# GpSimd makes the rests of the last layer's gelu outputs, with a new place for every stage

### Which function is being tuned?

```python
def _L0_ffn_ref(x, W1, B1, W2, B2, LN_G, LN_B):
    def _block(x, w1, b1, w2, b2):
        h = jax.nn.gelu(jnp.einsum('bsd,hd->bsh', x, w1) + b1, approximate=False)   # hidden 1024
        return jnp.einsum('bsh,dh->bsd', h, w2) + b2 + x
    for i in range(6):
        x = _block(x, W1[i], B1[i], W2[i], B2[i])
        if i < 5:
            x = _layernorm(x, LN_G[i], LN_B[i])
    return x

def _L0_attn_ref(hidden_states, W_in, conv_w, conv_b, A, D, dt_bias, norm_w, W_out):
    zxbcdt = hidden_states @ W_in                     # z 4096, x 4096, B and C 128 each, dt 64
    ...
    xbc = _causal_conv1d(xbc, conv_w, conv_b)         # 4 taps, then silu
    dt = softplus(dt + dt_bias)
    y = _ssd(x, dt, A, Bm, Cm, 128) + D[None, None, :, None] * x
    yg = y * _silu(z)
    yn = yg * rsqrt(mean(yg * yg) + 1e-05) * norm_w
    return yn @ W_out

xn = _layernorm(x)
out = x + _L0_attn_ref(xn, ...) + _L0_ffn_ref(xn, ...)
```

### Which lines change?

The function h_lo, which makes the rests of the gelu outputs in the last layer, moves from VectorE's program to GpSimd's; its wait, its operation and its size stay. Nearly all entries of the three tables change, so the order of the stages on every engine and in the DMA queue changes, but no stage is added or dropped. Of the tables the diff shows the entries that the prediction speaks of or that stand next to them; the other entries change in the same manner.

```diff
...
 PAIR_AT = {
-    "outputs": [43, 45, 48, 50, 53, 61, 63, 64, 102, 103, 106, 109, 112, 114, 122, 124],
-    "output_rows": [51, 52, 56, 57, 62, 82, 88, 89, 108, 111, 113, 116, 118, 123, 127, 131],
-    "silu_z": [2, 6, 12, 15, 21, 28, 31, 34, 69, 73, 81, 83, 87, 91, 98, 104],
-    "square": [47, 54, 57, 62, 65, 77, 80, 93, 115, 121, 126, 128, 131, 133, 136, 138],
-    "scale_o": [27, 31, 32, 38, 39, 53, 64, 69, 72, 76, 83, 89, 92, 95, 97, 100],
-    "add_squares": [33, 41, 42, 47, 54, 68, 75, 78, 85, 91, 94, 96, 99, 101, 102, 103],
...
+    "outputs": [44, 46, 49, 51, 53, 58, 63, 64, 102, 104, 106, 109, 112, 113, 123, 124],
+    "output_rows": [50, 52, 55, 57, 59, 79, 88, 100, 110, 111, 115, 117, 118, 125, 127, 128],
+    "silu_z": [4, 6, 9, 19, 23, 28, 31, 36, 72, 76, 80, 83, 88, 91, 96, 102],
+    "square": [47, 51, 54, 58, 67, 75, 100, 105, 114, 116, 118, 124, 130, 135, 136, 138],
+    "scale_o": [28, 29, 33, 38, 39, 45, 54, 57, 74, 75, 81, 84, 92, 96, 97, 101],
+    "add_squares": [34, 37, 43, 47, 49, 63, 77, 80, 83, 85, 87, 91, 98, 100, 103, 105],
...
 ONCE_AT = {
-    "silu_bc": 10,
-    "copy_steps": 7,
-    "step_rows": 7,
-    "fold_squares": 116,
...
+    "silu_bc": 2,
+    "copy_steps": 12,
+    "step_rows": 14,
+    "fold_squares": 114,
...
 MLP_AT = {
-    "w2_hi1": [None, None, None, None, None, 75],
-    "w2_lo1": [None, None, None, None, None, 79],
-    "h_hi0": [None, None, None, None, None, 108],
-    "h_hi1": [None, None, None, None, None, 112],
-    "h_hi2": [None, None, None, None, None, 114],
-    "h_lo0": [None, None, None, None, None, 113],
-    "h_lo1": [None, None, None, None, None, 115],
-    "h_lo2": [None, None, None, None, None, 117],
-    "residual": [16, 26, 49, 82, 104, None],
-    "w1_lo1": [None, 8, 24, 50, 74, 93],
-    "first0": [None, 17, 37, 59, 94, 119],
-    "first1": [None, 18, 39, 60, 97, 120],
-    "first2": [None, 19, 40, 69, 98, 125],
-    "first3": [None, 20, 41, 73, 100, 126],
-    "second0": [3, 23, 44, 67, 104, 128],
-    "second1": [4, 24, 46, 71, 105, 129],
-    "second2": [5, 25, 47, 76, 107, 132],
-    "second3": [6, 26, 49, 79, 110, 133],
...
+    "w2_hi1": [None, None, None, None, None, 102],
+    "w2_lo1": [None, None, None, None, None, 95],
+    "h_hi0": [None, None, None, None, None, 109],
+    "h_hi1": [None, None, None, None, None, 110],
+    "h_hi2": [None, None, None, None, None, 113],
+    "h_lo0": [None, None, None, None, None, 102],
+    "h_lo1": [None, None, None, None, None, 104],
+    "h_lo2": [None, None, None, None, None, 106],
+    "residual": [11, 27, 60, 78, 107, None],
+    "w1_lo1": [None, 7, 23, 44, 72, 94],
+    "first0": [None, 17, 38, 61, 92, 119],
+    "first1": [None, 18, 39, 62, 96, 120],
+    "first2": [None, 19, 40, 70, 98, 122],
+    "first3": [None, 20, 43, 72, 99, 131],
+    "second0": [3, 22, 42, 67, 103, 126],
+    "second1": [4, 24, 45, 68, 105, 129],
+    "second2": [5, 25, 47, 75, 107, 132],
+    "second3": [6, 26, 48, 78, 108, 133],
...
@@ -497,6 +497,12 @@
                 pool.tensor_tensor(w2lo[:, l % 2, m], w2raw[:, l % 2, m], w2hi[:, m].bitcast(F32),
                                    ALU.subtract).then_inc(w2_split[i], 1)
 
+            def h_lo(l, i):
+                m = slice(2 * i, 2 * i + 2)
+                pool.wait_ge(h_hi_done, TILES // 2 * SPLIT.index(l) + i + 1)
+                pool.tensor_tensor(hlo[:, m], h[:, m], hhi[:, m].bitcast(F32),
+                                  ALU.subtract).then_inc(h_split, 1)
+
             def add_squares(q):
                 pool.wait_ge(sq_done, q + 1)
                 if q == 0:
@@ -578,6 +584,12 @@
                     w2_lo(l, 0)
                 if (l := mlp_block("w2_lo1", at)) is not None:
                     w2_lo(l, 1)
+                if (l := mlp_block("h_lo0", at)) is not None:
+                    h_lo(l, 0)
+                if (l := mlp_block("h_lo1", at)) is not None:
+                    h_lo(l, 1)
+                if (l := mlp_block("h_lo2", at)) is not None:
+                    h_lo(l, 2)
 
             for at in places:
                 mlp(at)
@@ -1044,12 +1056,6 @@
                     dve.wait_ge(second_done, KH * SPLIT[n - 1] + 2 * i + 2)
                 dve.tensor_copy(hhi[:, m], h[:, m]).then_inc(h_hi_done, 1)
 
-            def h_lo(l, i):
-                m = slice(2 * i, 2 * i + 2)
-                dve.wait_ge(h_hi_done, TILES // 2 * SPLIT.index(l) + i + 1)
-                dve.tensor_tensor(hlo[:, m], h[:, m], hhi[:, m].bitcast(F32),
-                                  ALU.subtract).then_inc(h_split, 1)
-
             def conv_tap(dst, src, p0, k):
                 return dve.scalar_tensor_tensor(dst[:, k:TOK], src[:, 0:TOK - k],
                                                 par[:, p0 + TAPS - 1 - k:p0 + TAPS - k], dst[:, k:TOK],
@@ -1206,16 +1212,10 @@
                     w2_hi(l, 1)
                 if (l := mlp_block("h_hi0", at)) is not None:
                     h_hi(l, 0)
-                if (l := mlp_block("h_lo0", at)) is not None:
-                    h_lo(l, 0)
                 if (l := mlp_block("h_hi1", at)) is not None:
                     h_hi(l, 1)
-                if (l := mlp_block("h_lo1", at)) is not None:
-                    h_lo(l, 1)
                 if (l := mlp_block("h_hi2", at)) is not None:
                     h_hi(l, 2)
-                if (l := mlp_block("h_lo2", at)) is not None:
-                    h_lo(l, 2)
 
             for at in places:
                 mlp(at)
```

More of the change, by code:

```diff
@@ L62 @@
-    "conv0": [1, 4, 9, 14, 23, 29, 32, 37, 71, 75, 79, 82, 85, 90, 97, 102],
-    "silu_z": [2, 6, 12, 15, 21, 28, 31, 34, 69, 73, 81, 83, 87, 91, 98, 104],
-    "silu_x": [3, 8, 20, 22, 30, 33, 52, 53, 74, 88, 89, 95, 96, 100, 103, 120],
-    "decays0": [24, 26, 44, 48, 50, 55, 60, 63, 70, 84, 111, 113, 117, 119, 123, 125],
-    "decays1": [25, 27, 46, 49, 51, 56, 61, 66, 72, 86, 112, 114, 118, 122, 124, 129],
-    "square": [47, 54, 57, 62, 65, 77, 80, 93, 115, 121, 126, 128, 131, 133, 136, 138],
@@ L74 @@
-    "times_g0": [25, 27, 34, 37, 40, 45, 49, 53, 80, 82, 87, 90, 94, 96, 105, 107],
-    "times_g1": [26, 31, 35, 38, 42, 46, 52, 55, 81, 83, 88, 93, 95, 99, 106, 109],
-    "add_squares": [33, 41, 42, 47, 54, 68, 75, 78, 85, 91, 94, 96, 99, 101, 102, 103],
-    "w_lo0": [None, None, 1, 5, 9, 11, 17, 20, 29, 45, 51, 55, 58, 61, 65, 70],
-    "w_lo1": [None, None, 2, 6, 10, 14, 18, 21, 34, 46, 52, 57, 60, 62, 66, 71],
-    "load_srow": [None, None, 11, 18, 21, 25, 26, 28, 32, 38, 42, 51, 50, 58, 59, 60],
@@ L80 @@
-    "load_w": [None, None, None, 2, 3, 7, 9, 12, 17, 30, 36, 29, 40, 44, 45, 49],
-    "load_o": [13, 19, 23, 24, 27, 34, 43, 41, 39, 53, 52, 54, 55, 62, 61, 64],
+    "outputs": [44, 46, 49, 51, 53, 58, 63, 64, 102, 104, 106, 109, 112, 113, 123, 124],
+    "output_rows": [50, 52, 55, 57, 59, 79, 88, 100, 110, 111, 115, 117, 118, 125, 127, 128],
+    "tokens": [8, 13, 30, 32, 36, 41, 56, 60, 80, 84, 87, 90, 95, 101, 116, 121],
+    "project_x": [1, 7, 10, 15, 21, 28, 29, 35, 66, 69, 73, 76, 81, 83, 91, 94],
@@ new lines @@
+    "project_z": [2, 9, 12, 16, 23, 27, 31, 34, 65, 71, 74, 77, 82, 86, 89, 93],
+    "product_g": [37, None, None, None, None, None, None, None, 97, None, None, None, None, None, None, None],
+    "conv0": [1, 5, 10, 16, 22, 29, 32, 38, 70, 73, 79, 81, 86, 94, 97, 107],
+    "silu_z": [4, 6, 9, 19, 23, 28, 31, 36, 72, 76, 80, 83, 88, 91, 96, 102],
+    "silu_x": [3, 8, 20, 21, 33, 37, 56, 57, 74, 82, 90, 93, 99, 101, 122, 123],
+    "decays0": [24, 26, 42, 46, 49, 53, 59, 63, 66, 84, 110, 112, 115, 120, 125, 128],
@@ new lines @@
+    "decays1": [25, 27, 45, 48, 50, 55, 62, 64, 71, 85, 111, 113, 117, 121, 126, 131],
+    "square": [47, 51, 54, 58, 67, 75, 100, 105, 114, 116, 118, 124, 130, 135, 136, 138],
+    "scale_o": [28, 29, 33, 38, 39, 45, 54, 57, 74, 75, 81, 84, 92, 96, 97, 101],
+    "copy_tokens": [7, 14, 30, 34, 40, 52, 60, 65, 87, 89, 95, 98, 106, 119, 129, 134],
+    "finish": [34, 35, 41, 45, 46, 52, 57, 58, 87, 89, 90, 96, 99, 105, 111, 112],
+    "w_hi": [None, None, 1, 6, 9, 13, 16, 19, 23, 29, 59, 62, 65, 68, 71, 75],
@@ new lines @@
+    "taps": [2, 5, 12, 14, 15, 21, 26, 32, 61, 63, 64, 66, 73, 76, 78, 84],
+    "mask_rows": [12, 15, 24, 30, 32, 35, 41, 42, 46, 53, 76, 79, 82, 86, 90, 93],
+    "times_g0": [27, 30, 33, 37, 40, 47, 53, 55, 79, 82, 85, 88, 92, 95, 104, 107],
+    "times_g1": [28, 31, 36, 39, 42, 48, 54, 56, 81, 83, 86, 91, 94, 97, 106, 108],
+    "add_squares": [34, 37, 43, 47, 49, 63, 77, 80, 83, 85, 87, 91, 98, 100, 103, 105],
+    "w_lo0": [None, None, 1, 5, 8, 13, 17, 20, 26, 48, 51, 56, 61, 64, 68, 70],
@@ L82 @@
+    "w_lo1": [None, None, 2, 6, 9, 16, 18, 21, 31, 50, 52, 59, 62, 66, 69, 71],
+    "load_srow": [None, None, 11, 21, 22, 25, 27, 28, 32, 36, 49, 56, 55, 59, 60, 61],
+    "load_w": [None, None, None, 3, 4, 7, 9, 12, 15, 17, 31, 37, 40, 43, 44, 48],
+    "load_o": [13, 19, 23, 26, 24, 30, 34, 39, 50, 35, 53, 51, 57, 62, 64, 63],
 }
 ONCE_AT = {
```

(63 more changed lines are left out.)

### What did one profiled run look like?

How to read it: one execution, slowest core, us unless ns; L and a number is a source line. 1 busy time by engine, 2 the same in 40 slices (tenths; PEclk the granted TensorE clock), 3 DMA queues, 4 the chain that set the end, 5 groups by cost and what they waited for, 6 DMA issues and landing times.

```text
span 196.9 us, 4217 instructions; the slowest of 8 cores (196.2 to 196.9 us)
## 1 busy us (share of the span) xinstructions
PE 191.4 (97%) x1522; PEld 169.5 (86%) x1522; DVE 156.8 (80%) x303; ACT 156.5 (79%) x319; POOL 157.4 (80%) x149
## 2 busy tenths in 40 slices
PE   7999989999999999999999999999999999999994
PEld 6789879999999976778789999999997666897993
DVE  3757898965569999986997859798388997897762
ACT  3488486869989889998999997987888999994400
POOL 3108477989969969999877878998998997999770
PEclk9999999999999999999999999999999999999999
DMA  4999999499299991899999419697771333600001
GB/s 95 236 321 276 241 293 317 127 243 344 59 247 304 283 315 79 242 263 310 322 313 316 134 26 244 206 244 266 160 162 59 112 107 93 152 0 3 2 0 53
DMA packets 13381, 37.26 MB, mean 189 GB/s; under 512 B 1328, under 2 KB 2736, under 8 KB 12592
## 3 DMA queue, kind: packets, MB, share of 16 engines
q1 hardware_dynamic: 13360, 36.99, 64.4%
HBM read 36.46 MB, written 0.52 MB: 188 GB/s over the span
## 4 chain that ended last, share of the span: by engine, by line
PE 84%; DMA 5%; DVE 5%; SPq 2%; issue 1%; ACT 1%; DVEq 0%
PE ph L163 15%; PE pf L608 14%; PE po L608 14%; PE pz L163 11%; PE pxy L665 11%; PE pxy L163 10%; DMA wraw<-w_xz 5%; PE pt L647 4%; DVE whi L1023 1%; PE ph L767 1%; DVE bct L1054 1%; SPq L412 1%; DVE xt L1054 1%; PE pf L729 1%; PE pf L728 1%
## 5 line engine op out<-in xcount | busy, mean ns | idle before, releaser
L471 POOL TENSOR_TENSOR wlo<-wraw,whi 128x512 fp32r<-128x512 f32 x32 | 41.8, 1323 | 21.4 <-DVE whi L1023 21.4
L1054 DVE SCALAR_TENSOR_TENSOR xt<-pxy,par,xt 128x255 f32<-128x255 f32 (+2 forms) x96 | 38.6, 473 | 1.4 <-ACT xt L874 1.4
L608 PE MATMUL pf<-w2raw,h 128*64 128x256 f32 (+1 forms) x228 | 37.5, 379 | 0.0
L1072 DVE TENSOR_TENSOR dec<-dec,pz 128x768 f32<-128x768 f32 x32 | 29.3, 947 | 6.2 <-PE pz L815 4.1
L608 PEld LDWEIGHTS pf<-w2raw,h 128*64 128x64 f32 (+1 forms) x228 | 27.5, 160 | 6.0
L905 ACT ACTIVATE dec<-srow,tokpar 128x256 f32<-128x256 f32 x64 | 31.8, 496 | 0.1
L608 PE MATMUL po<-oraw,yg 128*64 128x256 f32 (+1 forms) x184 | 29.9, 379 | 0.0
L477 POOL TENSOR_TENSOR w1lo<-w1raw,w1hi 128x1024 fp32r<-128x1024 f32 x10 | 24.8, 2477 | 2.4 <-DVE w1hi L1029 2.4
L924 ACT ACTIVATE h<-ph,par 128x256 f32<-128x256 f32 x48 | 20.0, 471 | 8.1 <-PE ph L163 6.7
L608 PEld LDWEIGHTS po<-oraw,yg 128*64 128x64 f32 (+1 forms) x184 | 21.0, 157 | 5.0
L907 ACT ACTIVATE dec<-dec,tokpar 128x128 f32<-128x128 f32 x64 | 24.8, 387 | 0.0
(11 more groups left out here) (139 smaller groups left out, 489.6 us busy)
## 6 DMA issues: line engine op xcount, KB each, us to landing
wraw<-w_xz SPq DMA_DIRECT2D x16, 512.0 KB, 9.5
srow<-cs_rows SPq DMA_DIRECT2D x16, 512.0 KB, 8.1
w2raw<-w SPq DMA_DIRECT2D x6, 1024.0 KB, 12.1
w1raw<-w SPq DMA_DIRECT2D x10, 512.0 KB, 6.6
oraw<-w_out SPq DMA_DIRECT2D x16, 257.0 KB, 7.5
lrow<-ln_rows SPq DMA_DIRECT2D x5, 384.0 KB, 7.4
w1raw<-w SPq DMA_DIRECT2D x3, 256.0 KB, 5.6
dec<-w_bcdt SPq DMA_DIRECT2D x1, 384.0 KB, 7.1
```

Source lines behind the costliest of these rows:

```text
L471: pool.tensor_tensor(wlo[:, q % 2, part], wraw[:, q % 3, part], whi[:, q % 2, part].bitcast(F32), ALU.subtract).then_inc(w_split, 1)
L608: last = pe.matmul(dst[cs], lhs[:, cs], rhs, start=start, stop=stop, skip_group_check=True)
L1054: return dve.scalar_tensor_tensor(dst[:, k:TOK], src[:, 0:TOK - k], par[:, p0 + TAPS - 1 - k:p0 + TAPS - k], dst[:, k:TOK], ALU.mult, ALU.add)
L1072: dve.tensor_tensor(d, d, pz[:, 0:LW].unsqueeze(1).broadcast_to([P, HPT, LW]), ALU.mult).then_inc(l_done, 1)
```

### What were the times without the change?

| | before |
|---|---|
| median of 3 runs | 198.64 us (198.25 to 198.75) |
| profiled execution | 198.72 us, span of the slowest core 196.9 us |
| spans of the eight cores | 196.2 to 196.9 us |
| granted TensorE clock, mean | 1.0 of full speed |
| busy: TensorE | 191.4 us (97%) |
| busy: weight loads (overlap TensorE) | 169.5 us |
| busy: VectorE, ScalarE, GpSimd | 156.8, 156.5, 157.4 us (80%, 79%, 80%) |
| chain that ended last | TensorE 84%, DMA 5%, VectorE 5% |

### Did it help?

New time over old: 1.0057, so slower.

The changed kernel takes 199.53 us (median of 16 executions), the kernel before 198.56 us in the same sessions. The ratio is 1.0057, with a 95% interval of 1.0043 to 1.0072: slower by about 1.1 us, or by 0.97 us between the two medians. Two of the 16 executions of the kernel before took 230 us and are not in the ratio. The profiled execution took 199.18 us, with a span of 197.4 us on its slowest core; the eight spans are 196.4 to 197.4 us, 196.9 in the mean, against 196.2 to 196.9 and 196.6.

What follows compares the result with a forecast made beforehand. TensorE was taken to bound the kernel where the change acts. Moved work 0, opening wait -0.7 to 0 and stalls 0 to 0.6 us led to 198.5 us expected, range 197.8 to 200.0.

Steps and rivals of the forecast that it cites:

- TensorE bounds the kernel: Where the change acts: TensorE's busy time equals the stretch from 60 to 90 and 170 to 180 us, 14.17 of the last 17.
- the moved subtractions cost nothing on the path: Last layer's end: three subtractions, about 3.6 us on GpSimd, add 0 to the path as long as no product waits.
- the wait for the first token transposes: TensorE's 0.7 us wait behind ScalarE's silu: new places can move it, worth -0.7 to 0 us.
- the term for new stalls: On the path, where a rest or a weight's split comes late: adds 0 to 0.6 us.
- the forecast, 0.1 us faster: Whole kernel: 198.5 us expected, with chances of 0.19 for faster, 0.50 for the same, 0.31 for slower.
- The strongest rival: Before the second product: GpSimd late at first rest, TensorE waits 1 to 2 us, about 200.2 us; no chance of its own.

### Why was the prediction right on the moved work and wrong on the outcome?

The main cause of what was measured, as far as the traces show one: in the new order GpSimd adds the per-token step terms too late, TensorE waits near 57 us for what hangs on them, and its stream is longer on every core, by 0.64 us in the mean, where the medians of the time differ by 0.97. The new places put the MLP residual of layer 0, the first row masks and a weight split ahead of that small addition, so it ran at 48.33 us instead of 35.34. ScalarE sat idle for 0.73 us before eight heads' decays, its silu of z ended at 57.7 us, and TensorE waited 0.4 to 0.5 us before the projection of z: on all eight cores, and in no core before. With the addition put ahead of the weight split and nothing else changed, the wait was gone, and on two cores with the full clock from 38 to 109 us that stretch of TensorE's work, the same matmuls in the same order, took 70.07 and 70.08 us instead of 70.81, 0.73 less. With the rests back on VectorE and the new places kept, the wait stayed, and from the same first matmul near 38 us to its last TensorE took the same 157.4 to 157.6 us. That the repair returns as much in the time of the whole kernel at the full clock wasn't measured, since the chips of those runs granted less.

- That TensorE bounds the kernel, so that only its waits count, was right. The stretch from 28 us to its last matmul is 165.2 us before and 165.8 after, within 0.2 us on all eight cores; less the 0.73 us of the wait it is 165.1, so the rest of the new order is worth no more than 0.1 us.
- That the moved subtractions cost nothing on the path was right for the kernel as changed. They took 1.27, 1.46 and 1.26 us, 4.0 in all, where 3.6 were forecast from half of a 128x1024 subtraction, and each was done 0.6 us or more before its product. It was not free in itself: moved with the old places kept, the residual and the inverse root came so late that 0.5 us were added behind the last matmul. The new places avoid that, and lose more at 57 us.
- That the wait for the first token transposes could give up to 0.7 us has the right size only by luck. That wait of 0.7 us stood on the slowest core alone; two others had 0.2 and five none, and after the change three have 0.2, so in the mean of eight cores it gave less than 0.1 us. The opening up to 28 us did become 0.26 us shorter in the mean (28.33 to 28.07), but two cores that never had that wait gained the most, 0.57 and 0.62 us. Where they gained it was not found, and one traced execution of each kernel does not show that the order did it.
- The step that failed is the term for new stalls, "0 to 0.6 for stalls where a rest or a weight's split comes late". It came from reading only the end, around the moved work, though nearly every place in the kernel had changed. The stall lay in the first third, behind a stage of 0.46 us that the forecast had not listed, and it was there on every traced core that had the full clock from 33 to 58 us with these places, twelve in three traces: a certain loss of 0.73 us, not a chance between 0 and 0.6. So the forecast, 0.1 us faster, had the wrong sign. The trace before held the warning: ScalarE worked from 48.12 to 56.97 us without a gap, and TensorE used the result at 57.30, so a delay of 0.7 us at the chain's head had only 0.33 us of room.
- The size: 199.53 us lies within the range of 197.8 to 200.0, 1.0 us above the 198.5 held likeliest. TensorE's stream accounts for 0.64 of that and the shorter opening takes 0.26 off again; the rest, about as much as the cause found, is the spread told of below. The top of the range lies above what the forecast's own terms add up to, 198.6 and 0.6 or 199.2 us; the measured time lies above that sum.
- The strongest rival, GpSimd reaching the first rest 1 to 2 us late, did not happen: the first rest was done at 182.33 and used at 182.98, 0.65 us ahead.

What stays open is the rest of the loss, some 0.6 of the 0.97 us. In the one traced execution of each kernel the mean core span rose by 0.4 us (196.56 to 196.94), as the stream and the opening say, and the time by 0.46. Over 126 core spans with a clock of at least 0.998 after the change the mean is 197.15, 0.6 above the one execution before. The time follows the slowest of eight cores, and this lies 0.34 us above the mean in the one execution of the kernel before whose cores are known, and 0.24 to 1.67 us above it, 0.57 in the median, in the 16 after. In both traces the cores differ almost only in the opening, by 0.7 us before and 1.0 after, while their streams from there on agree within 0.2 us; so in these two executions the spread arises in the first 28 us. Whether it is wider after the change, and whether the order has a part in it, was not tried. In two of the 16 the slowest core had a clock of 0.991 and was alone 1.6 to 1.7 us above the mean.

### What carries over to other kernels?

When a change lays out every stage anew, walk the whole order of the engines that feed the bottleneck, not only the stretch of the moved work: ask for each small stage moved back which chain starts with it, and whether that chain has a gap before its result is used. An engine with a fifth of its time free can still have a stretch of 9 us without a pause, and a delay at its head arrives whole at its end. And work that costs nothing where it is used may still push back what stands behind it in the same queue: here, with only the rests moved and the old places kept, 4 us on GpSimd moved the inverse root's end from 5.9 us ahead of the span's end to 4.5 us, and that was too late by 0.5 us.

### What did the runs show of the hardware?

A subtraction on VectorE can take almost four times as long beside GpSimd. The rest of the MLP input, 128x512, started on VectorE 0.19 us ahead of GpSimd's weight split in the kernel before, here GpSimd and then VectorE:

```profile
36.31 2.85 POOL L477 TENSOR_TENSOR w1lo<-w1raw,w1hi 128x1024 fp32r<-128x1024 f32 x1
```

```profile
36.12 0.78 DVE L1128 TENSOR_TENSOR flo<-xf,fhi 128x512 fp32r<-128x512 f32 x1
```

With only the rests of the last layer moved to GpSimd, and so the same order of stages here, GpSimd was first by 0.02 us on a core whose clock had been low from 21 to 37 us:

```profile
36.54 2.37 POOL L477 TENSOR_TENSOR w1lo<-w1raw,w1hi 128x1024 fp32r<-128x1024 f32 x1 [1.23 <-DVE w1hi L1041]
```

```profile
36.56 2.90 DVE L1134 TENSOR_TENSOR flo<-xf,fhi 128x512 fp32r<-128x512 f32 x1
```

and TensorE waited for it:

```profile
PE ph L163 <- DVE flo L1134: 1.6, 1, 1.6
```

The 0.78 us became 2.90, ending 0.55 us after GpSimd's split, and the wait of 1.6 to 1.8 us was there on all four cores of that die. The GPSIMD Engine Reference of the Trainium skill, section 8 (Key points), says that GpSimd shares its SBUF interfaces with VectorE and that instructions of VectorE with two SBUF inputs are among those that contend; this case's traces agree, with 2.90 us against 0.78 for the same subtraction. In the new places VectorE makes this rest ahead of the rounding that releases GpSimd's split, and it takes 0.69 us. On one chip with the lower clock (means of 0.85 to 0.92 by core) variants of the changed kernel with the new places were 0.6 to 1.2% faster than the kernel before; on the other, without an interval, the changed kernel was 0.3% faster and the two variants 0.2% faster and 0.1% slower; at the full clock the changed kernel is 0.57% slower. So the two orders don't stand alike on every chip. That the clock is the reason, and this contention the way, wasn't tried.

Section 4.1 (Engine selection) of the GPSIMD Engine Reference of the Trainium skill holds two-input elementwise work on GpSimd to be about twice as slow as on VectorE. Two of the rests took 0.68 us on VectorE, and 1.26 to 1.46 on GpSimd, so the traces agree; the third took 1.77 us on VectorE, while GpSimd was making residual additions.

The granted clock differs between chips with the same program: full in every stretch of the windows in the first two traces, and 0.81 in stretches on two others, which made the kernel before 217.3 to 219.4 us there instead of 198.6.
